# Batch 1's keys and batch 2's x, k and v in an attention kernel's opening: another order on TensorE and SyncE

### What does this kernel compute?

```python
h = layernorm(x)
q = h @ Wq.T
k, v = split(ctx @ Wkv.T)
s = where(causal, q_heads @ k_heads.T / 4, min)
x = x + (softmax(s) @ v_heads) @ Wout.T
x = x + experts(layernorm(x)) + shared(layernorm(x))
```

### What does the change do?

In TensorE's order k 1 moves ahead of q 0, v 1 ahead of q 1, and x 2 and v 2 from between the score units to the end of the opening; q 2, x 3 and v 3 are spread over the score units anew. k 1 takes the bank of ring o, so m's three banks go to other jobs: v 0 gets the bank of k 0, x 1 that of x 0, v 1 that of q 0, q 1 that of v 0, k 2 that of x 1, x 2 that of v 1 and v 2 that of q 1. The products of ones stay only before k 0. ScalarE's calls follow the new order: `normalise(1)` stands ahead of `copy_q(0)`, `normalise(2)` ahead of `copy_q(1)`. VectorE makes the scales of batch 1 within the split of k 0, after its middle part and ahead of its low part. SyncE sends all parts of k of batch 0 and then all of q.

```diff
--- before.py
+++ after.py
@@ -81,7 +81,7 @@
 )
 
 
-KEEP_BUSY = {("k", 0): 11, ("q", 0): 3, ("x", 1): 2, ("s", 0, 0): 4}
+KEEP_BUSY = {("k", 0): 11}
 
 
 NORM2_STAGES = ("stats 0", "stats 1", "mean", "eps", "guess", *("times v", "times r", "step") * 3, "rows 0", "rows 1")
@@ -98,7 +98,7 @@
 
 
 
-OPENING_FILL = {1: (("x", 2),), 3: (("q", 2),), 5: (("v", 2),), 7: (("x", 3),), 9: (("v", 3),)}
+OPENING_FILL = {1: (("q", 2),), 4: (("x", 3),), 7: (("v", 3),)}
 
 
 def pe_order():
@@ -106,7 +106,8 @@
     steps = []
 
 
-    steps.extend([("k", 0), ("x", 0), ("q", 0), ("k", 1), ("v", 0), ("x", 1), ("q", 1), ("v", 1), ("k", 2)])
+    steps.extend([("k", 0), ("x", 0), ("k", 1), ("q", 0), ("v", 0), ("x", 1), ("v", 1), ("q", 1),
+                  ("k", 2), ("x", 2), ("v", 2)])
     for u in range(3 * NG):
         steps.append(("s", 0, u))
         steps.extend(OPENING_FILL.get(u, ()))
@@ -156,7 +157,7 @@
 
 
 
-OTHER_RING = {("q", 2): "o"}
+OTHER_RING = {("k", 1): "o", ("q", 2): "o"}
 
 
 class Ring:
@@ -418,13 +419,9 @@
 
                     t_ring.wait(sp, ("st", b - ROW_BUFS, NG - 1, 2))
                     after_shift(b - ROW_BUFS + 1)
-                rows_of("k", b, 0)
-                if b == 0:
-                    rows_of("q", b, 0)
-                rows_of("k", b, 1)
-                rows_of("k", b, 2)
-                for part in range(1 if b == 0 else 0, 3):
-                    rows_of("q", b, part)
+                for k in "kq":
+                    for part in range(3):
+                        rows_of(k, b, part)
 
             def store_base(b):
 
@@ -665,10 +662,11 @@
                 nc.scalar.activation(dst[:, lo:hi], src[:, lo:hi, 1], ACT.Sqrt, bias=eps[:, 0:1]).then_inc(done, 1)
 
             def copy_k(b):
-                m_ring.wait(act, ("k", b))
+                ring = ring_of(("k", b))
+                ring.wait(act, ("k", b))
                 if b >= 2:
                     act.wait_ge(rows_in["k"][b - 2], SENT)
-                nc.scalar.activation(parts["k"][:, b % 2, 0, :], m_ring.bank(("k", b))[:], ACT.Copy).then_inc(lead_ready, 1)
+                nc.scalar.activation(parts["k"][:, b % 2, 0, :], ring.bank(("k", b))[:], ACT.Copy).then_inc(lead_ready, 1)
 
             def copy_v(b):
                 m_ring.wait(act, ("v", b))
@@ -799,21 +797,21 @@
             copy_k(0)
             copy_x(0)
             std_of(1)
+            normalise(1)
             copy_q(0)
-            normalise(1)
             copy_k(1)
+            copy_x(1)
             copy_v(0)
             std_of(2)
-            copy_x(1)
+            copy_v(1)
             normalise(2)
+            copy_q(1)
             std_of(3)
-            copy_q(1)
-            copy_v(1)
             copy_k(2)
             copy_x(2)
             normalise(3)
+            copy_v(2)
             copy_q(2)
-            copy_v(2)
             copy_x(3)
             copy_v(3)
             load_table(ACT.Exp)
@@ -915,7 +913,8 @@
                 ring.wait_emptied(dve, job)
                 nc.vector.tensor_copy(parts[k][:, b % 2, 1, :], rest[:, n, :]).then_inc(mid_ready, 1)
                 if b == 0:
-
+                    if k == "k":
+                        scale_of(1)
                     dve.wait_ge(mid_ready, 2 * b + n + 1)
                     nc.vector.tensor_tensor(parts[k][:, 0, 2, :], rest[:, n, :], parts[k][:, 0, 1, :],
                                             ALU.subtract).then_inc(low_ready, 1)
@@ -1175,7 +1174,6 @@
             scale_of(0)
             stats_of(1)
             split(0, 0, "k")
-            scale_of(1)
             stats_of(2)
             split(0, 1, "q")
             split(1, 0, "k")
@@ -1298,10 +1296,11 @@
 
             def keys(b):
                 job = ("k", b)
+                ring = ring_of(job)
                 if b == 0:
 
                     pe.wait_ge(ones_ready, 1)
-                m_ring.begin(pe, job)
+                ring.begin(pe, job)
                 if b == 0:
                     pe.wait_ge(consts, 2)
                     pe.wait_ge(lat_in, 16)
@@ -1309,9 +1308,9 @@
                 if b == 1:
                     pe.wait_ge(later_lat_in, 16)
                 for m in range(2):
-                    last = nc.tensor.matmul(m_ring.bank(job)[:, S * m:S * m + S], wkv[:, P * m:P * m + P], lat[:, b, :],
+                    last = nc.tensor.matmul(ring.bank(job)[:, S * m:S * m + S], wkv[:, P * m:P * m + P], lat[:, b, :],
                                             start=True, stop=True)
-                m_ring.filled(last, job)
+                ring.filled(last, job)
 
             def values(b):
                 job = ("v", b)
```

### What did one profiled run look like?

One profiled execution on the slowest core, in us unless ns is written; L12 is line 12 of the kernel. 1 busy time (PEld: TensorE's weight loads), 2 busy tenths in 40 slices (PEclk: granted clock), 3 DMA queues, 4 the chain that ended last, 5 costly groups with the idle time before them and its releaser, 6 DMA issues.

```text
span 199.1 us, 3911 instructions
## 1 busy us (share of the span) xinstructions
PE 180.5 (91%) x1364; PEld 136.4 (69%) x1364; DVE 125.7 (63%) x360; ACT 80.2 (40%) x173; POOL 97.1 (49%) x129
## 2 busy tenths in 40 slices
PE   7989799899887999899989897998999999999990
PEld 2666676586654876569747685787877888777870
DVE  2794686977599259964494646888676554353054
ACT  2584456573286227550468313512133333332000
POOL 7836791868783004620055000043687888777202
PEclk9999999999999999999999999999999999999997
DMA  5856665111598368411951075954145444545786
GB/s 173 219 146 203 183 192 154 43 44 55 154 333 256 95 183 264 136 53 34 287 177 57 0 240 174 311 161 161 56 79 79 57 91 93 79 59 72 174 278 211
DMA packets 22459, 28.94 MB, mean 145 GB/s; under 512 B 2457, under 2 KB 17801, under 8 KB 22441
## 3 DMA queue, kind: packets, MB, share of 16 engines
q1 hardware_dynamic: 18944, 23.06, 38.3%
q0 software_dynamic: 3184, 5.38, 13.8%
q10 hardware_dynamic: 313, 0.27, 0.4%
HBM read 15.91 MB, written 6.42 MB: 112 GB/s over the span
## 4 chain that ended last, share of the span: by engine, by line
PE 56%; DVE 7%; issue 2%; ACT 1%; DVEq 1%; ACTq 0%
PE s_ps L1608 10%; PE s_ps L1502 9%; PE m_ps L1627 7%; PE m_ps L1518 6%; PE m_ps L1578 5%; PE m_ps L1460 3%; PE o_ps L1422 3%; PE t_ps L1596 2%; PE o_ps L1618 2%; DVE top L932 2%; PE t_ps L1540 2%; PE m_ps L1484 2%; PE t_ps L1406 2%; PE m_ps L1437 1%; PE m_ps L1472 1%
## 5 line engine op out<-in xcount | busy, mean ns | idle before, releaser
L565 POOL TENSOR_SCALAR_AFFINE_SELECT probs<-probs 128x256 f32<-128x256 f32 (+1 forms) x48 | 23.0, 486 | 42.5 <-ACT probs L708 41.5
L932 DVE TENSOR_REDUCE top<-s_ps 128x2 f32<-128x512 f32 (+1 forms) x48 | 32.1, 685 | 8.2 <-PE s_ps L1372 7.6
L708 ACT ACTIVATE probs<-t_ps 128x512 f32<-128x512 f32 x48 | 27.6, 597 | 8.8 <-PE t_ps L1406 6.0
L1502 PE MATMUL s_ps<-xn_t,sgu 128*128 128x256 f32 (+1 forms) x96 | 23.5, 384 | 0.7 <-DVE s_mid L1017 0.7
L1406 PE MATMUL t_ps<-q_rows,k_rows 128*128 128x256 bf16 (+1 forms) x128 | 19.6, 247 | 1.9 <-ACT probs L708 1.1
L1502 PEld LDWEIGHTS s_ps<-xn_t,sgu 128*128 128x128 f32 (+1 forms) x96 | 16.5, 182 | 3.9 <-DVE s_mid L1017 1.1
L1369 PE MATMUL s_ps<-mask_b,ident_b 128*128 128x256 bf16 (+1 forms) x48 | 14.9, 311 | 3.9 <-DVE top L932 3.3
L1372 PE MATMUL s_ps<-k_rows,q_rows 128*128 128x128 bf16 (+1 forms) x128 | 18.3, 246 | 0.0
L630 POOL DMA_INDIRECT xn<-xn_d,tok_i x4 | 3.9, 978 | 23.9 <-DVE tok_i L1110 23.3
L1136 DVE TENSOR_TENSOR e_mid<-s_ps,e_act 128x176 f32<-128x176 f32 x16 | 5.5, 341 | 14.5 <-ACT e_act L756 13.3
L1406 PEld LDWEIGHTS t_ps<-q_rows,k_rows 128*128 128x128 bf16 x128 | 10.1, 98 | 6.4 <-ACT probs L708 2.9
(11 more groups left out here) (191 smaller groups left out, 387.7 us busy)
## 6 DMA issues: line engine op xcount, KB each, us to landing
k_rows<-k_parts SPq DMA_DIRECT2D x24, 128.0 KB, 2.4
q_rows<-q_parts SPq DMA_DIRECT2D x24, 128.0 KB, 2.4
k_rows<-in_w_dn SPq DMA_DIRECT2D x12, 176.0 KB
out<-xs SPq DMA_DIRECT2D x8, 256.0 KB, 2.3
wgu_early<-in_w_gu SPq DMA_DIRECT2D x4, 352.0 KB
q_rows<-in_w_gu SPq DMA_DIRECT2D x4, 352.0 KB
v_ones<-in_w_gu SPq DMA_DIRECT2D x4, 352.0 KB
probs<-in_w_gu SPq DMA_DIRECT2D x4, 352.0 KB
```

Of the source, the lines that this page charges most:

```text
L565: nc.gpsimd.affine_select(out=v, in_=v, compare_op=ALU.is_ge, fill=0.0, base=0, pattern=[[0, v.shape[1]], [1, P]], channel_multiplier=-1). ...
L708: t_ring.emptied(nc.scalar.activation(probs[:, g % 2, u, :], t_ring.bank(job)[:], ACT.Exp, scale=HD ** -0.5), job)
L932: s_ring.emptied(nc.vector.tensor_reduce(dst, src, AX.X, ALU.max), job)
L1502: last = nc.tensor.matmul(s_ring.bank(("gu", b, c))[0:size, S * half:S * half + S], sgu[:, hc, half, at:at + size], xn2_t[:, hc, S * b:S * ...
```

### What were the times without the change?

| | |
|---|---|
| median of 3 timed runs | 202.97 us (201.26, 202.97, 204.8) |
| the profiled execution | 200.8 us |
| its span, first to last instruction | 199.1 us |
| mean granted TensorE clock | 0.993 |
| TensorE busy | 180.5 us, 91% of the span |
| VectorE, GpSimd, ScalarE busy | 125.7, 97.1, 80.2 us |
| first score unit of batch 0 starts | 18.44 us |
| shift of batch 0 is transposed | 31.65 us |

### What was predicted before the run?

TensorE, busy 180.5 of 199.1 us, was taken to set the pace. The terms -0.76 and -0.99 sum to -1.75 us: 200.8 to 199.05 us profiled, 201.2 us on the timed runs' scale, range 198.8 to 203.8.

### What happened to the run time?

Change in run time: -0.96%.

| | before | changed |
|---|---|---|
| median of 20 timed runs | 201.97 us (200.57 to 204.8) | 199.93 us (198.51 to 202.38) |
| ratio to before, 95% interval | | 0.9904 [0.9879, 0.9929] |
| profiled execution, its span | 200.8, 199.1 us | 199.57, 197.8 us |
| first score unit starts | 18.44 us | 18.39 us |
| shift of batch 0 is transposed | 31.65 us | 30.59 us |

The change makes the kernel 1.0% faster, 1.9 us of 202. The forecast was 1.75 us: a ratio of 199.05 / 200.8 = 0.9913. Executions of one kernel lie some 2% apart, mostly with the granted clock: those with a mean near 0.987 instead of 0.995 take some 1.8 us more, so the ratio leaves out the slowest, and over all runs here the ones at 0.990 and above have a median of 201.1 us before (74 of them) and 199.5 us changed (21), 1.6 us apart.

What follows compares the result with a forecast made beforehand.

Steps and rivals of the forecast that it cites:

- Steps 1 and 3: SyncE, opening: k's six issues run 7.47 to 11.3, q's to 15.15; last rows land at 16.9 instead of 18.3.
- Step 4: TensorE before the scores: v 2 waits for VectorE's subtraction until 16.8; scores start at 17.68, 0.76 us earlier.
- Step 5: First scores to shift: x 2 and v 2 leave; 12.2 instead of 13.2 us, shift at 29.9 instead of 31.65.
- step 2: TensorE before q 0: k 1 awaits latents landing at 7.6, starts near 7.7; q 0 at 8.56 instead of 8.18.
- rival B: k 1 ahead of q 0: late latents delay the shift one for one; loses if landing after 9.4; chance 0.1.
- rival C: TensorE's opening: k 1 and q 0 at 1.2 GHz add 2.7 us, 201.75 us profiled; chance 0.04.
- Step 6: From the shift at 31.65 to the end: the stretch stays as it is, 167.4 us.
- the slow start: TensorE's first products of ones, 0.41 us apiece against 0.21 later: starts at 1.2 GHz, 2.4 by k of batch 0.

Runs made afterwards that it cites:

- rows_back: The changed kernel with SyncE's row order of before for batch 0, all else changed; ratio to before 0.9960.
- latents_late: The changed kernel with the transfer of the latents of batches 1 to 3 behind the two last x loads on SyncE; ratio to before 1.0016.
- the repeat: The changed kernel itself, unaltered, run once more; ratio to before 0.9911.
- rows_alone: The kernel before with SyncE's new row order alone; ratio to before 0.9964.
- xv_back: The changed kernel with x and v of batch 2 back between the score units, all else changed; ratio to before 0.9948.
- v2_first: The changed kernel with v 2 in the bank of v 1, x 2 after the first score unit, q 2 after the third; ratio to before 0.9914.
- lat1_first: The changed kernel with the latents of batch 1 in their own transfer ahead of x of batch 1; ratio to before 0.9914.

### Why was the prediction right?

Steps 1 and 3 (SyncE) hold: six and six issues of 0.64 us, and rows_back shows that the order is worth 1.0 us in the trace here, 1.1 by the timed runs. The forecast stood for a stop that goes altogether; 0.4 us of it are left in the first profile, because the copy of q 0 ends at 11.79, and nothing in the second.

Step 4 (the chain to v 2) holds from q 0 on: forecast 17.68 - 8.56 = 9.12 us from q 0 to the scores, measured 9.12 in both profiles, with the 4.37 us in it and the wait at v 2's bank. That the last digit agrees is luck, since two misses of 0.11 us cancel: v 2 starts 8.15 us after q 0 and not 8.26, because q 0 takes 1.89 us and not 1.99, and v 2 holds TensorE up for 0.97 us and not 0.86.

Step 5 holds as well: 12.2 us forecast, 12.20 measured, with the stops on VectorE's maxima in the places laid out and of the sizes laid out. Counted from start to start, where a unit of four heads holds TensorE for 0.44 us and one of two for 0.33, they are 0.51 us before the unit at 22.43, 0.18 and 0.44 before those at 23.72 and 24.49, and 0.62 and 0.26 before those at 26.97 and 27.56. The brackets show only three, 1.08 us together, since they count from the end of the pipeline's tail.

The term that was mis-sized is step 2, the wait for the latents: 7.6 us was taken from the one landing that the trace of before shows; they landed near 8.2 and 8.0, and k 1 also takes 0.97 us to q 0, not 0.86. So x 0 to q 0 became 2.47 and 2.04 us, where 1.72 was forecast, and the scores of the profiled execution started 0.05 us earlier instead of 0.76. All signs that the prediction named as times of TensorE (q 0 at 8.5 to 8.6, scores near 17.7, shift near 29.9) missed by this alone. That is rival B, in part: its mechanism is real, and between the two profiles of the changed kernel its price is one for one (0.43 us at q 0 and at the shift). latents_late loses the gain at a landing near 9.5, where the text had put 9.4, but that agreement is luck: 1.5 us of its loss is the clock, rival C, and not the landing. In the nine profiles whose loads are those of before, the latents landed 4.8 to 6.5 us after their issue, with a median of 5.5; the 5.3 of the prediction was a fair sample, and 7.1, the point where rival B loses, was not reached.

Step 6 holds: 167.45 before, 167.21 and 167.71 after.

With step 2 as measured the sum of the prediction is 1.00 and 1.43 us, and from x 0 to the shift the two profiles are 1.02 and 1.45 us shorter than before: the mechanism gives that much. The timed runs have 1.9 us, with an interval from 1.4 to 2.4, and 1.8 from 1.0 to 2.6 in the repeat; at a granted clock of 0.990 and above the medians differ by 1.6. So the forecast of 1.75 lies nearer to the timed runs than its own terms do, and that is in part luck. The profiled executions differ by 1.23 us, since that of before was one of its faster ones (200.8, where the median is 201.97). Whether the timed runs won more than the profiles, by earlier latents or by the clock, stays open; the intervals do not show it. The 201.2 us of the prediction lies 1.3 over the measured 199.93, 1.0 of it because the median of three runs before was 202.97 and that of twenty is 201.97.

What the parts give together is not their sum. In the traces undoing the row order costs 1.00 us, the filler 1.43, the moved x and v 0.74, together more than twice the 1.0 to 1.45 us of the whole; the timed runs say 1.1, 1.2 and 0.8, each with an interval of some 0.7 to 0.9 us either way, too wide to prove it alone. Each opens room that another fills: the early rows are worth half in the order of before, where filler stands before the scores (rows_alone), and the moved work takes the place of a wait for rows (1.63 us in xv_back). No run undoes v 1's place, ScalarE's order, VectorE's scales of batch 1 or k 1's bank alone; what each of these is worth stays open.

### What carries over to other kernels?

Filler that keeps an engine busy during a wait is a place for work that must be done later anyway; once that work stands there, the filler is plain cost. When work moves ahead of a chain's head, price what it waits for by the spread of that wait over executions, not by one trace, since one landing is one sample. And lay out a stretch bound by two engines with the measured pitch (start to start) of each instruction: such a layout came within 0.02 us here, while the wait on the latents missed by 0.3 to 0.75.

### What was not expected of the hardware?

TensorE's granted clock fell to 1.2 GHz behind stops of 1.85 and 2.36 us early in the kernel (latents_late, which had one of 1.16 us shortly before, and v2_first), while stops of 0.84 (changed), 1.30 (lat1_first) and 1.63 us (xv_back) left it at 2.4. From 1 to 3 us the granted clock reads 1.00 in the profiles of both kernels, although the products of ones follow each other at twice the distance there, 0.43 us, that they have later (0.21); so the granted clock does not show the slow start that the prediction read from these distances. And in three of the fourteen profiles it fell near 143 us, with no stop at all: rows_alone, windows and TensorE's timeline there:

```profile
143.00:144.00 1.00, 1.00 (x17) 1.00 (x16) 0.66 (x4) 0.00 (x0) 1.00 (x1) 1.00 0.09 29
144.00:145.00 1.00, 1.00 (x5) 0.75 (x3) 0.97 (x3) 0.67 (x2) 0.69 (x2) 0.52 0.31 15
```

```profile
139.65 1.35 PE L1604 MATMUL s_ps<-wgu_early,xg_t 128*128 128x352 f32 x4
...
141.70 2.05 PE L1574 MATMUL m_ps<-tok_vals,onehot 128*128 128x6 bf16 x32
...
144.10 2.56 PE L1604 MATMUL s_ps<-wgu_early,xg_t 128*128 128x352 f32 x4
```

The engine counts as busy throughout, but the 32 products ahead of the fall have six columns each; the expert product behind it takes 2.56 us instead of 1.35, and the stretch from the shift to the end 169.3 us instead of 167.2. Which executions it strikes was not found; the other profiles pass the same products at full clock.
